# First pair's first layer dense in the last sequence, the other three as one sorted group, result stores from ScalarE's queue

## The edit

The first layer's expert work of pair 0 is no longer sorted. In the last sequence all eight experts and the shared one are computed for its 512 tokens: 14 steps, each two products of 512 columns (`up_first`), a bias on ScalarE, a product on VectorE and a silu; then 19 down products for each chunk (`down_first`), weighted by the router's weights and added up on VectorE (`merge_first`). Pairs 1, 2 and 3 form one group of 12 chunks and 31 tiles, scattered at the start of turn 0, all done in its score slots; their shared experts are computed at the start of turn 0 too. The results of a group are fetched pair by pair. The slots of turns 1 to 3 begin one unit sooner; turn 3 does 8 of its 15 tiles, and the other 7 come after it, ahead of the last group. The results of tiles are stored from ScalarE's queue; SyncE only loads. The buffers are laid out anew to make room for the weights of all experts.

```diff
-GROUPS = (("f", (0,)), ("f", (1,)), ("f", (2, 3)), ("m", (0,)), ("m", (1,)), ("m", (2,)), ("m", (3,)))
+GROUPS = (("f", (1, 2, 3)), ("m", (0,)), ("m", (1,)), ("m", (2,)), ("m", (3,)))
...
 SLOTS = (
-    {"u0": (0, 2), "u1": (2, 5), "u2": (5, 8), "u3": (8, 11), "u4": (11, 14), "u5": (14, 17), "proj": (17, 20), "mlp": (20, 23)},
-    {"u2": (0, 1), "u3": (1, 3), "u4": (3, 5), "u5": (5, 7), "proj": (7, 11), "mlp": (11, 15)},
-    {"u2": (0, 1), "u3": (1, 3), "u4": (3, 5), "u5": (5, 7), "proj": (7, 11), "mlp": (11, 15)},
-    {"u2": (0, 1), "u3": (1, 3), "u4": (3, 5), "u5": (5, 7), "proj": (7, 11), "mlp": (11, 15)},
+    {"u0": (0, 5), "u1": (5, 10), "u2": (10, 15), "u3": (15, 20), "u4": (20, 25), "u5": (25, 31)},
+    {"u1": (0, 2), "u2": (2, 4), "u3": (4, 6), "u4": (6, 8), "u5": (8, 10), "proj": (10, 13), "mlp": (13, 15)},
+    {"u1": (0, 2), "u2": (2, 4), "u3": (4, 6), "u4": (6, 8), "u5": (8, 10), "proj": (10, 13), "mlp": (13, 15)},
+    {"u1": (0, 1), "u2": (1, 2), "u3": (2, 3), "u4": (3, 4), "u5": (4, 5), "proj": (5, 7), "mlp": (7, 8)},
 )
+DONE_IN_SCORES = tuple(slots["u5"][1] for slots in SLOTS)
+DONE_IN_TURN = tuple(max(hi for _, hi in slots.values()) for slots in SLOTS)
+UP_ORDER = (*range(E, E + 4), *range(E), E + 4, E + 5)
+DOWN0 = (4, 0, 2, 4)
 
 
...
-            def store_block(g, k):
-
-                b = BLOCK0[g] + k
-                lo, hi = 4 * k, min(4 * (k + 1), TILES[g])
-                sp.wait_ge(s["y_ready"], TILE0[g] + hi)
-                sp.dma_start(rows_of(made[g])[:, lo:hi, :], y_ring[:, b % 2, 0:hi - lo, :]).then_inc(s[f"stored{b % 2}"], 16)
-
...
             load_pair(PAIRS - 1)
-            blocks_of(0)
-            blocks_of(1)
-            for g in range(2, len(GROUPS)):
-                blocks_of(g)
-                if g > 3:
-                    final_rows(g - 4)
+            sp.dma_start(a_b2, t["a_b2"].partition_broadcast(P)).then_inc(s["w_c_in"], 16)
+            sp.dma_start(a_w1, t["a_w1"]).then_inc(s["w_c_in"], 16)
+            sp.dma_start(a_w2, t["a_w2"]).then_inc(s["w_c_in"], 16)
+            sp.dma_start(m_up, t["shared_up"][0, :, :]).then_inc(s["w_c_in"], 16)
+            sp.dma_start(m_down, t["shared_down"]).then_inc(s["w_c_in"], 16)
+            for g in range(len(GROUPS)):
+                if g >= 3:
+                    final_rows(g - 3)
+                for k in range(BLOCKS[g]):
+                    load_block(g, k)
+            final_rows(PAIRS - 2)
             final_rows(PAIRS - 1)
...
+            scatter(0)
+            weights(0, 0, 3)
+            pool.wait_ge(s["sent0"], 16 * SENT[0])
+            weights(0, 3, W_RING)
...
+                early = W_RING - LAG[GROUPS[i][0]]
+                in_scores, in_turn = min(DONE_IN_SCORES[i] + early, TILES[i]), min(DONE_IN_TURN[i] + early, TILES[i])
+                weights(i, W_RING, in_scores)
+                if i == 0:
+                    fetch(0)
                 if i + 1 < PAIRS:
                     for k, _ in A_NORMS:
                         inverse_root(k, i + 1)
+                if i < 2:
+                    fetch(1 + i)
+                in_proj = min(SLOTS[i].get("proj", (0, DONE_IN_SCORES[i]))[1] + early, TILES[i])
                 inverse_root("n5", i)
-                weights(g, in_scores, in_proj)
+                weights(i, in_scores, in_proj)
...
+            def gate_of_first(k):
+
+                act.wait_ge(s["sf_up"], k + 1)
+                act.activation(gate3[k % 3], ps[:, first_bank(k) + 1, :], ACT.Identity, bias=b3[:, UP_ORDER[k]:UP_ORDER[k] + 1])\
                     .then_inc(s["sf_gate"], 1)
 
+            def hidden_of_first(k):
+
+                act.wait_ge(s["sf_prod"], k + 1)
+                act.activation(hid0[:, UP_ORDER[k] - 1:UP_ORDER[k] + 1, :], prod, ACT.Silu).then_inc(s["sf_hid"], 1)
+
...
+                if k % 4 == 0:
+                    after(act, f"stored{b % 2}", 16 * (b // 2))
+                if k % 4 == 0 and k > 0:
+                    store_block(g, k // 4 - 1)
+                act.activation(y_ring[:, b % 2, k % 4, :], ps[:, tile_banks(j)[2], 0:P], ACT.Copy).then_inc(s["y_ready"], 1)
+                if k == TILES[g] - 1:
+                    store_block(g, k // 4)
+
+            def store_block(g, k):
+
+                b = BLOCK0[g] + k
+                lo, hi = 4 * k, min(4 * (k + 1), TILES[g])
+                act.wait_ge(s["y_ready"], TILE0[g] + hi)
+                act.dma_start(rows_of(made[g])[:, lo:hi, :], y_ring[:, b % 2, 0:hi - lo, :]).then_inc(s[f"stored{b % 2}"], 16)
...
+            def up_first(k):
+
+                if k >= 2:
+                    pe.wait_ge(s["sf_prod"], k - 1)
+                i = UP_ORDER[k]
+                for j, w in enumerate((w1, w3)):
+                    mm = pe.matmul(ps[:, first_bank(k) + j, :], w[:, i * P:(i + 1) * P], hT0, start=True, stop=True)
+                mm.then_inc(s["sf_up"], 1)
+
+            def down_first(c):
+
+                cs = slice(c * P, (c + 1) * P)
+                if c == 3:
+
+                    pe.wait_ge(s["merged"], 1)
+                for e in range(E):
+                    if c == 0 and e % 2 == 0:
+
+                        pe.wait_ge(s["sf_hid"], 3 + e // 2)
+                    o = ps[:, DOWN0[c] + e % 2, (e // 2) * P:(e // 2 + 1) * P]
+                    pe.matmul(o, hid0[:, e, cs], w2[:, e, :], start=True, stop=False)
+                    pe.matmul(o, hid0[:, E + e // 2, cs], w2r[:, e, :], start=False, stop=True)
+                if c == 0:
+                    pe.wait_ge(s["sf_hid"], UP0 // 2)
+                    pe.wait_ge(s["rwT_ready"], 1)
+                if c >= 2:
+
+                    pe.wait_ge(s["merged"], c - 1)
+
+                o = ps[:, 7 - c % 2, 0:P]
+                pe.matmul(o, hid0[:, E + 4, cs], w2[:, E, :], start=True, stop=False)
+                pe.matmul(o, hid0[:, E + 5, cs], w2r[:, E, :], start=False, stop=False)
+                pe.matmul(o, rwT[:, cs], b2[:, :], start=False, stop=True).then_inc(s["sf_down"], 1)
+
+            def route_f():
+
...
             turn_heads(SEQS - 1, 1, 0)
-            tiles(0, 5, 6)
+            up_first(12)
             turn_heads(SEQS - 1, 1, 1)
             project_out(SEQS - 1, SEQS, 1, False)
-            tiles(0, 6, 11)
+            up_first(13)
+            pe.wait_ge(s["x_updated"], CH * SEQS)
+            turn_f(1)
+            pe.wait_ge(s["rw_ready"], 1)
+            turn_weights(0, 6)
+            pe.wait_ge(s["sf_prod"], UP0)
             turn_f(2)
-            tiles(0, 11, TILES[0])
+            down_first(0)
+            down_first(1)
             turn_f(3)
-            tiles(1, 0, 2)
-            route_f(2)
-            tiles(1, 2, 6)
-            counts(2)
-            tiles(1, 6, TILES[1])
-            shared_up(2, 0, (5, 6), ())
-            shared_up(2, 1, (2, 7), (("base_added", 2), ("slots_ready", 3)))
-            turn_weights(2, 0, (("prod_done", TILE0[2]),))
-            shared_down(2, 1)
+            pe.wait_ge(s["f_hT"], PAIRS)
+            down_first(2)
+            down_first(3)
+            pe.wait_ge(s["merged"], 3)
+            route_f()
 
...
                 if i == 0:
-                    shared_up(3, 0, (4, 5), (("y_ready", TILE0[2]),))
-                    turn_weights(3, 7, (("rwT_ready", 3),))
-                    shared_up(3, 1, (4, 5), (("sf_prod", 7),))
-                    shared_down(3, 6)
-                    pe.wait_ge(s["rwT_ready"], 4)
+                    pe.wait_ge(s["v_pad"], 1)
+                    shared_up(1, 0)
+                    counts(0)
+                    shared_up(1, 1)
+                    turn_weights(1, 7)
+                    pe.wait_ge(s["slots_ready"], 1)
+                    shared_down(1)
+                    for p in range(2, PAIRS):
+                        shared_up(p, 0)
+                        turn_weights(p, 7)
+                        shared_up(p, 1)
+                        shared_down(p)
+                    pe.wait_ge(s["rwT_ready"], PAIRS)
                 else:
-                    up_m(i - 1)
-                    counts(2 + i)
-                    down_m(i - 1)
-                    pe.wait_ge(s["slots_ready"], 3 + i)
+                    up_m(i - 1, 4)
+                    counts(i)
+                    down_m(i - 1, 6)
+                    pe.wait_ge(s["slots_ready"], i + 1)
...
-            up_m(PAIRS - 1)
+            up_m(PAIRS - 1, 2)
             counts(LAST_GROUP)
-            down_m(PAIRS - 1)
-            pe.wait_ge(s["shared_added"], PAIRS)
+            down_m(PAIRS - 1, 1)
+            tiles(PAIRS - 1, DONE_IN_TURN[PAIRS - 1], TILES[PAIRS - 1])
             tiles(LAST_GROUP, 0, TILES[LAST_GROUP])
 
...
+            def product_of_first(k):
+
+                dve.wait_ge(s["sf_gate"], k + 1)
+                if k % 2 == 0 and k >= 2:
+
+                    dve.wait_ge(s["sf_hid"], k // 2)
+                dve.scalar_tensor_tensor(prod[:, k % 2, :], ps[:, first_bank(k), :], b1[:, UP_ORDER[k]:UP_ORDER[k] + 1], gate3[k % 3],
```

(203 more changed lines are left out.)

596 lines of the change are left out of this document (270 added, 326 removed).

## The computation

```
x = hidden_states                                  # 8 sequences x 256 tokens x 128, f32
x = x + delta_rule_attention(layernorm(x))         # gated recurrence, 16 heads
x = x + moe_1(layernorm(x))                        # per token: router, 2 of 8 experts, one shared
    #  scores = softmax(h @ gate_w.T); top 2 of scores + gate_b; weights = scores of those
    #  expert(h) = silu((h @ w1 + b1) * (h @ w3 + b3)) @ w2 + b2      hidden size 176
x = x + attention_block(layernorm(x))              # 4 batches (pairs) of 512 tokens: causal softmax, 16 heads, MLP 512
x = x + moe_2(layernorm(x))                        # router, 2 of 8 experts, one shared
    #  expert(h) = gelu(h @ up) @ down                                 hidden size 512
```

## The kernel as it stood

| what | value |
|---|---|
| measured times | 1539.01, 1548.09, 1547.49 us (median 1547.49) |
| the profiled execution | 1545.7 us, span 1543.8 us |
| mean granted TensorE clock | 0.853 |
| TensorE busy | 1187.1 us, 77% |
| VectorE busy | 917.4 us, 59% |
| ScalarE busy | 669.8 us, 43% |
| GpSimd busy | 542.1 us, 35% |

### Profiler output for the unedited kernel

The page is one execution under the profiler, slowest core; times in us unless marked ns, Lnnn a source line. Parts: engine busy times, 40 slices in busy tenths (PEclk is TensorE's granted clock), DMA queues, the critical chain, the costliest instruction groups (busy, mean ns, idle before and its releaser), DMA issues.

```text
span 1543.8 us, 28311 instructions
## 1 busy us (share of the span) xinstructions
PE 1187.1 (77%) x10951; PEld 914.2 (59%) x10983; DVE 917.4 (59%) x2516; ACT 669.8 (43%) x1450; POOL 542.1 (35%) x465
## 2 busy tenths in 40 slices
PE   4779898989989898986756477777687787778753
PEld 3456666666757576765646356555556556565553
DVE  6898989999999998762523434435342533522300
ACT  4655574747475656442223133354153243334311
POOL 4241614334351616143344272212612421511342
PEclk8778798999989898966967699699699889889977
DMA  2009600000000000002234332310512332241153
GB/s 79 14 2 177 206 11 2 11 1 5 8 2 11 3 8 2 28 2 63 70 103 132 91 122 87 99 41 24 180 29 82 106 96 68 82 143 47 57 184 108
DMA packets 89540, 99.75 MB, mean 65 GB/s; under 512 B 14983, under 2 KB 73104, under 8 KB 89280
## 3 DMA queue, kind: packets, MB, share of 16 engines
q0 software_dynamic: 17360, 59.46, 12.3%
q1 hardware_dynamic: 70448, 38.36, 9.3%
q10 hardware_dynamic: 1600, 0.12, 0.1%
HBM read 76.82 MB, written 28.20 MB: 68 GB/s over the span
## 4 chain that ended last, share of the span: by engine, by line
PE 40%; DVE 27%; issue 17%; ACT 6%; DMA 4%; POOL 3%; SPq 0%; ACTq 0%; POOLq 0%; DVEq 0%
PE ps L1693 7%; PE ps L1704 4%; DVE arena L2162 4%; DVE arena L2260 4%; DMA arena<-sent 3%; DVE arena L2263 3%; PE ps L1537 2%; PE ps L1937 2%; PE ps L1479 2%; PE ps L1550 2%; PE ps L1398 2%; DVE arena L2233 1%; PE ps L1381 1%; PE ps L1680 1%; DVE arena L2235 1%
## 5 line engine op out<-in xcount | busy, mean ns | idle before, releaser
L1693 PE MATMUL ps<-arena 128*128 128x128 f32 x904 | 154.0, 325 | 45.5 <-issue 23.7
L1693 PEld LDWEIGHTS ps<-arena 128*128 128x128 f32 x904 | 139.2, 235 | 56.0 <-issue 50.8
L2162 DVE SCALAR_TENSOR_TENSOR arena<-ps,conv_w,arena 128x255 f32<-128x255 f32 (+2 forms) x384 | 162.5, 475 | 10.0 <-ACT arena L894 5.3
L2472 DVE COPY arena<-ps 128x128 f32<-128x128 f32 x113 | 32.6, 289 | 179.7 <-PE ps L1680 165.7
L1704 PE MATMUL ps<-arena 128*128 128x128 f32 x692 | 113.1, 308 | 5.7 <-ACT arena L1068 5.7
L667 POOL TENSOR_TENSOR o_rstd<-ssq,half_power 128x16 f32<-128x16 f32 x16 | 47.1, 2942 | 194.3 <-DVE ssq L2301 194.3
L1680 PE MATMUL ps<-con,arena 128*128 128x128 f32 x113 | 38.9, 344 | 97.2 <-DMA arena<-sent 40.1
L1704 PEld LDWEIGHTS ps<-arena 128*128 128x128 f32 x692 | 102.6, 222 | 7.5 <-ACT arena L1057 4.8
L680 POOL TENSOR_SCALAR arena<-arena 32x1024 f32<-32x1024 f32 x32 | 88.5, 2765 | 51.2 <-DVE arena L2274 49.1
L1061 ACT ACTIVATE arena<-ps 128x512 f32<-128x512 f32 x60 | 35.8, 597 | 159.4 <-PE ps L1693 159.4
L2260 DVE TENSOR_TENSOR arena<-arena 128x30 f32<-128x30 f32 (+14 forms) x240 | 95.1, 396 | 7.3
(11 more groups left out here) (309 smaller groups left out, 3074.0 us busy)
## 6 DMA issues: line engine op xcount, KB each, us to landing
arena<-sent SPq DMA_DIRECT2D x23, 256.0 KB, 5.2
made<-arena SPq DMA_DIRECT2D x23, 256.0 KB, 3.0
sent<-nought SPq DMA_DIRECT2D x6, 960.0 KB, 10.3
table_m<-in_routed_up SPq DMA_DIRECT2D x1, 2048.0 KB, 13.0
table_m<-in_routed_down SPq DMA_DIRECT2D x1, 2048.0 KB, 17.4
table_f<-in_w SPq DMA_DIRECT2D x3, 512.0 KB, 10.4
sent<-nought SPq DMA_DIRECT2D x1, 1472.0 KB, 10.6
arena<-sent SPq DMA_DIRECT2D x7, 192.0 KB, 3.1
```

The source lines that it names most:

```text
L1693: mm = pe.matmul(ps[:, bank, i * P:(i + 1) * P], w[:, a:a + P], xT[:, j % XT_RING, :], start=True, stop=True)
L2162: ins = dve.scalar_tensor_tensor(conv_tile(f, m)[:, sh:SEQ], ps[:, PAIR_BANK[p], j * SEQ:(j + 1) * SEQ - sh], conv_w[:, m, TAPS - 1 - sh:T ...
```

## Forecast, written ahead of the run

Chains and waits, then TensorE, were taken to set the pace around the change. 1547 - 80 (ahead of the first turn) + 95 (in it) - 45 (stores) - 15 (end) gave about 1502 us, range 1455 to 1548.

## Measured

New time over old: 0.9394, so faster.

The changed kernel takes 1452.91 us (median; 1451.18 to 1455.23) against 1547.79 us for the kernel before on the same chips: a ratio of 0.9394 with a 95% interval of 0.935 to 0.9438, 94.9 us less. The profiled execution took 1453.55 us, its span 1451.6 us, with a mean granted clock of 0.879 (before: 0.853).

What follows compares the result with a forecast made beforehand.

Steps and rivals of the forecast that it cites:

- ahead of the first turn 80 us less: Last sequence and stretch to the first turn: 97 us to become 72 and 120 us to become 65, minus 80.
- in the first turn 95 more: First turn, 185 us before: routing and scatters plus 25, shared experts plus 25, eight tiles plus 30, first combine plus 15.
- the stores 45 less: Stores on ScalarE let SyncE load ahead: some 15 of 22 transpose waits, 3.7 us each, should go, minus 45.
- the rest 15 less: At the end, seven tiles fill the 19 us gap before the last group: minus 15 us.
- The work removed: First layer: 22 expert tiles fewer (53 to 31), 4.4 us of TensorE each, 97 us in all.
- The dense layer: Pair 0 dense adds 28 wide products (37 us) and 76 small ones (about 48 us), less 12 us shared expert.
- Waits that left with the tiles: Between last sequence and first turn, chains and waits set the pace, then TensorE; 120 us to become 65.
- by 35 and not 50: Start of first turn: routing, places and 24 scatters no longer hidden, plus 25 us; two more shared experts, plus 25.
- 45 for tiles and the combine: First turn: eight more tiles plus 30 us, and the first combine waiting for all 31 results plus 15.
- The 15 us for the first combine: First turn: combine waits for all 31 results to be stored and fetched while TensorE has nothing, plus 15 us.

## Afterwards

### Why the prediction was right in its direction and missed the size

The kernel went from 1547.8 to 1452.9 us. About 33 us of the 95 come from the stores of results: with their move from SyncE's queue to ScalarE's alone on the old kernel the time fell by 34 us, and undoing it alone on the new one cost 32. The main cause of the rest: **sorted tiles and the scatter, norm and fetch chains between them gave way to cheap dense products, which made the stretch ahead of the first turn 115 us shorter, while the first turn, with the stores still on SyncE, gives back 78 (53 with the store move).** That leaves 37 us. With 22 of the old kernel's 30 early tiles left out, and nothing put in their place, it fell by 78 us, 3.5 us a tile; with the dense products of the new kernel issued a second time it rose by 24 to 30 us. The three later turns with the end are another 24 us shorter with the stores on SyncE; the new slot plan is worth some 4 us of that by the times and 6 by stages, and the remainder has no cause shown.

By stage and term, forecast against measured: ahead of the first turn 80 us less against 115; in the first turn 95 more against 78; the stores 45 less against 32 to 34; the rest 15 less against 24. So the largest miss is the first, by 35 us.

- **The work removed, near by luck.** The forecast priced the 22 tiles at 97 us of TensorE work. They cost 78 us. The amount was near, but not for the reason given: at full clock a tile's up products, transpose and down products together take 1.7 us (919.2 to 920.9 us in the new trace), not 4.4. The rest of its 3.5 us were waits and half clock. Between 755 and 896 us of the old trace TensorE waited 17.5 us in three cases for which the profile names no releaser (the weight gathers had just been issued, behind other work in GpSimd's list), 14.3 for VectorE's copies, 13.2 for block loads, 7.0 for a gather.
- **The dense layer, the step that failed.** The forecast priced it at 37 us for the wide and 48 us for the narrow products, 73 us net of the shared expert, by multiplying instructions by their mean duration (0.66 and about 0.3 us). Consecutive products overlap: in the new trace, at full clock, eight narrow ones of a sorted tile began at 919.23 us and the product behind them at 920.19, which is 0.12 us each, while the mean duration near there is 0.29 us. The row that the forecast used showed the same, 44.4 us busy for 240 instructions with a mean of 344 ns, 0.19 us each. Issuing the layer's products twice cost 24 to 30 us where durations say about 75. With the two measured prices the work ahead of the first turn falls by 43 to 48 us net (67 less 24 by the profiles, 78 less 30 by the times), where the forecast had 20 to 25; that is more than half of the missing 35. The Trainium skill says in "Perfetto Trace Analysis", section "Identifying the Most-Contended Engine", that matmul busy share is not a good measure of how close TensorE is to its roofline, because its instructions are pipelined and look smaller in the trace. This trace agrees that they are pipelined, but here they look larger: 0.12 us from start to start against a mean duration of 0.29 us.
- **Waits that left with the tiles, under-priced.** The forecast named chains and waits in this stretch and let it shrink from 120 to 65 us; that part alone shrank by 88. (The last sequence before it came out as forecast, 27 us shorter against 25.) Even without those 22 tiles the old kernel began its first turn 48 us later than the new one: TensorE worked 25 of 62 us there and waited 13.6 us for a norm held by a scatter and 13.7 us for the shared expert's chain. In the last sequence of the old kernel TensorE also waited 9.3 us once for GpSimd, which had a scatter ahead of the next product of the first attention; the new one has no such wait. The granted clock, 0.78 and 0.73 in the two old stretches, is 0.95 and 0.86 in the new ones, so the same product is also shorter: eight up instructions took 2.05 us near 813 us in the old trace, at half clock, and 1.13 us three microseconds later at full clock.
- **The first turn, over-priced.** The forecast gave back 95 us before any credit for the stores; with the stores on SyncE it is 78. The chain from the qkv products to the first row maximum grew from 24.2 to 59.3 us, by 35 and not 50, as the shared experts run while GpSimd issues its 24 scatters. The rest of the turn grew by 18 us in the new kernel (42 with the stores on SyncE), where the forecast had 45 for tiles and the combine; with eight tiles left out the turn was 20 us shorter. The 15 us for the first combine did not appear: its fetches were issued by 943.6 us, and VectorE came to it at 950.6, right behind a copy of attention results.
- **The stores, right in kind, the term mis-sized.** The forecast took 45 us from a wait of 82 us in 22 cases. That row adds the waits of matmuls and of their weight loads, which are the same gaps seen twice; TensorE's own were 40.1 us in 11. The measured worth is 32 to 34 us.
- **The end, wrong.** Seven tiles in the 19 us gap were to win 15 us. The old slot plan, tried on the new kernel, has the fourth turn and end 4.6 us shorter, so they lost: TensorE still waited 7.0 and 12.2 us there. Of the 10 us that the end gained, 6.5 are lost again when the stores go back to SyncE; the store move alone made it 12.9 us shorter in the old kernel.

Left open: no run separates how the 48 us split over the scatter, the norms, the shared expert and the granted clock; that was read from waits. Turns 1 and 2 are 10 us shorter each even with the stores on SyncE, and the slot plan explains 4 to 7 of that. In turn 1 the old trace has a wait of 5.7 us before a tile's up products (at 1114 us) that the new one lacks.

### What to carry to other kernels

Price TensorE work by the distance between starts in a run of instructions, not by the mean duration of one: here durations said 75 us for products that cost 24 to 30. Then price the waits by themselves. A sorted tile cost 3.5 us here with its chain of gather, load and hand-overs, and 2.5 us inside slots where other work fills the gaps, against 1.7 us of TensorE at full clock. Where one queue issues loads and stores in program order, a store that waits for a result holds back the next load (40.1 us of waits for loads before, 7.4 after); giving the stores to the engine that makes the results was worth a third of this whole change.

### What the runs showed of the hardware that was not expected

- In a run of indirect transfers of 128 rows each took GpSimd 1.28 to 1.30 us, start to start (the first of a run 1.4), for scatters and fetches alike: the eight of a fetch hold the engine for 10 us. In the new first turn this cost next to nothing, and only just: the fetch of the second pair held GpSimd from 961.9 to 972.1 us, and VectorE had the variance for the norm behind the projection ready at 971.8, which GpSimd took up at 972.15. The last transfers of that fetch and the norm's rows in the timeline of the kernel after:

```profile
969.82 1.00 POOL L744 DMA_INDIRECT arena<-made,slots_i  x1 [0.30 <-issue]
971.13 1.00 POOL L744 DMA_INDIRECT arena<-made,slots_i  x1 [0.30 <-issue]
971.62 0.17 DVE L2206 TENSOR_SCALAR var_eps<-mv 128x4 f32<-128x4 f32 x1
972.15 1.14 POOL L704 TENSOR_TENSOR rstd<-var_eps,half_power 128x4 f32<-128x4 f32 x1
```

- A store issued from ScalarE took 0.37 us on its queue (0.45 once) in the old kernel with the store move alone, and no stage of that kernel became longer.
